# Three fp32r products for the expert gate and up and for the feed-forward down, with split weights kept in SBUF

### What does this kernel compute?

```python
    def _L0_ffn_ref(hidden_states, w_gate, w1, w3, w2):
        E, TOPK, H, I = (8, 2, 256, 512)
        ...
        out = jnp.zeros_like(x)
        for e in range(E):
            h = jax.nn.silu(x @ w1[e]) * (x @ w3[e])
            out = out + h @ w2[e] * weights[:, e:e + 1]
    ...
    def _L1_ffn_ref(x, w_gate, w_up, w_down):      # 256 -> 1024 -> 256
        h = jax.nn.silu(jnp.einsum('bsh,hi->bsi', x, w_gate)) * jnp.einsum('bsh,hi->bsi', x, w_up)
        h_sparse = _sparsify_2to4(h)               # keeps the 2 largest of every 4
        return jnp.einsum('bsi,ih->bsh', h_sparse, w_down)
    ...
    x = x + 0.5 * _L0_ffn_ref(_layernorm(x, axis=-1), ...)
    x = x + _L0_attn_ref(...)
    x = x + 0.5 * _L0_ffn_ref(...)
    x = x + 0.5 * _L1_ffn_ref(...)
    x = x + _L1_attn_ref(...)
    x = x + 0.5 * _L1_ffn_ref(...)
```

### What does the change do?

The expert layer keeps a high and a low part of gate and up of all experts. ScalarE writes the high parts, VectorE the low ones in the place of the loaded weights, three experts ahead of the items; x is split for every item. Eleven small buffers now lie in tensors that are no longer needed when the items begin. In the feed-forward layer down is three fp32r products too, with h and its weights split; the turn of h now stands between gate and up of the second half, down follows one tile behind, and VectorE splits the first part of the gate weights. Cut to its core:

```diff
 # expert layer
+        w_hi = {n: sp.sb(f"w_{n}_hi", [P, EXPERTS * KD, INNER], F32R) for n in ("gate", "up")}
+        w_lo = {n: sp.sb(f"w_{n}_lo", [P, EXPERTS * KD, INNER], F32R) for n in ("gate", "up")}
...
 # VectorE
+            def split_weights(e):
+                for n, name in enumerate(("gate", "up")):
+                    own = slice(e * KD, (e + 1) * KD)
+                    dve.wait_ge(q["w_hi_done"], 2 * e + n + 1)
+                    nc.vector.tensor_tensor(w_lo[name][:, own, :], f32(w_lo[name][:, own, :]), f32(w_hi[name][:, own, :]),
+                                            ALU.subtract).then_inc(q["w_lo_done"], 1)
+            def low_x(i):
+                dve.wait_ge(q["xT_done"], i + 1)
+                nc.vector.tensor_tensor(xT_lo[i % 2][:], xT_ps[:, 0:D].rearrange("p (k n) -> p k n", k=KD), f32(xT_hi[i % 2][:]),
+                                        ALU.subtract).then_inc(q["xT_lo_done"], 1)
...
+            for e in range(SPLIT_AHEAD):
+                split_weights(e)
+            low_x(0)
             for i in range(ITEMS):
+                if i + 1 < ITEMS:
+                    low_x(i + 1)
                 product(i)
                 if i:
                     weigh(i - 1)
+                if i + SPLIT_AHEAD < EXPERTS:
+                    split_weights(i + SPLIT_AHEAD)
...
 # ScalarE
+            def high_weights(e):
+                act.wait_ge(expert_loaded[e], 48)
+                for name in ("gate", "up"):
+                    own = slice(e * KD, (e + 1) * KD)
+                    nc.scalar.copy(w_hi[name][:, own, :], f32(w_lo[name][:, own, :])).then_inc(q["w_hi_done"], 1)
...
+            for e in range(SPLIT_AHEAD):
+                high_weights(e)
             copy_x(0)
             for i in range(ITEMS):
...
+                if i + SPLIT_AHEAD < EXPERTS:
+                    high_weights(i + SPLIT_AHEAD)
...
 # TensorE
             def project(i, e, name, bank, done):
                 for k in range(KD):
-                    last = nc.tensor.matmul(bank[:].unsqueeze(1), xT[i % 2][:, k, :], w_in[name][:, bass.ds(e * KD + k, 1), :],
-                                            start=(k == 0), stop=(k == KD - 1))
+                    own = bass.ds(e * KD + k, 1)
+                    last = matmul3(nc, bank[:].unsqueeze(1), (xT_hi[i % 2][:, k, :], xT_lo[i % 2][:, k, :]),
+                                   (w_hi[name][:, own, :], w_lo[name][:, own, :]), start=(k == 0), stop=(k == KD - 1))
...
 # feed-forward layer, GpSimd
-            for n, c in w_parts:
-                if n == "gate":
-                    split_low(pool, nc.gpsimd, n, c)
+            split_low(pool, nc.gpsimd, "gate", 1)
+            pool.wait_ge(down_loaded, 64)
+            pool.wait_ge(w_dn_hi_done, 1)
+            nc.gpsimd.tensor_tensor(w_dn_lo[:], w_dn[:], f32(w_dn_hi[:]), ALU.subtract).then_inc(w_dn_lo_done, 1)
...
 # VectorE (h_low: hT_lo = hT_ps - hT_hi, one half of a tile)
                 product(t, 0)
+                if t >= 2:
+                    add(t - 2)
+                if t:
+                    for c in range(2):
+                        h_low(t - 1, c)
+                product(t, 1)
                 if t < LAST:
                     x_low(t + 1)
-                if t >= 2:
-                    add(t - 2)
                 if t + 2 < TT:
                     normalize(t + 2)
-                product(t, 1)
...
 # ScalarE
                 silu(t, 1)
+                if t == 0:
+                    act.wait_ge(down_loaded, 64)
+                    nc.scalar.copy(w_dn_hi[:], w_dn[:]).then_inc(w_dn_hi_done, 1)
+                else:
+                    turned(t - 1)
                 act.wait_ge(h_done, 2 * t + 2)
                 if t:
                     act.wait_ge(sparse, t)
                 nc.scalar.activation(mag[:], h[t % 2][:], ACT.Abs).then_inc(mag_done, 1)
-                if t:
-                    turned(t - 1)
...
 # TensorE
-                    last = nc.tensor.matmul(out_ps[:], hT[:, k, :], w_dn[:, k, :], start=(k == 0), stop=(k == KF - 1))
+                    last = matmul3(nc, out_ps[:], (hT_hi[:, k, :], hT_lo[:, k, :]), (w_dn_hi[:, k, :], w_dn_lo[:, k, :]),
+                                   start=(k == 0), stop=(k == KF - 1))
...
             for t in range(TT):
-                ups(t, 0)
+                gate(t, 0)
+                up(t, 0)
                 if t < LAST:
                     turn_x(t + 1)
-                if t >= 2:
-                    down(t - 2)
-                ups(t, 1)
+                gate(t, 1)
                 if t:
                     turn_h(t - 1)
-            down(LAST - 1)
+                up(t, 1)
+                if t:
+                    down(t - 1)
```

More of the change, by code:

```diff
@@ L171 @@
 AHEAD = 4
+SPLIT_AHEAD = 3
 def moe_layer(nc, xres, stats, ident, route, w_gate, w1, w3, w2, rows, sums, pool_dma, tag):
@@ L190, in moe_layer @@
         wg = sp.sb("w_gate", [P, KD, EXPERTS])
-        w_in = {n: sp.sb(f"w_{n}", [P, EXPERTS * KD, INNER]) for n in ("gate_up", "up")}
+        w_hi = {n: sp.sb(f"w_{n}_hi", [P, EXPERTS * KD, INNER], F32R) for n in ("gate", "up")}
+        w_lo = {n: sp.sb(f"w_{n}_lo", [P, EXPERTS * KD, INNER], F32R) for n in ("gate", "up")}
         w_dn = sp.sb("w_down", [P, EXPERTS * KI, D])
@@ L222, in moe_layer @@
         slot_w = sp.sb("slot_w", [P, COLS])
[L224 to L229, removed]
+        later = xnT[:].rearrange("p k n -> p (k n)")
+        g = [later[:, b * INNER:(b + 1) * INNER] for b in range(2)]
+        h = [later[:, (2 + b) * INNER:(3 + b) * INNER] for b in range(2)]
+        later = xn[:].rearrange("p t d -> p (t d)")
+        hT = [later[:, b * KI * P:(b + 1) * KI * P].rearrange("p (k n) -> p k n", k=KI) for b in range(2)]
+        y = [later[:, 2 * KI * P + b * D:2 * KI * P + (b + 1) * D] for b in range(2)]
+        xg = [sp.sb(f"x_rows{b}", [P, D])[:] for b in range(2)]
+        xg += [later[:, 2 * KI * P + b * D:2 * KI * P + (b + 1) * D] for b in range(2, 4)]
+        later = in_row[:].rearrange("p a n -> p (a n)")
+        xT_hi = [later[:, b * D:(b + 1) * D].rearrange("p (k n) -> p k n", k=KD) for b in range(2)]
+        xT_lo = [later[:, (2 + b) * D:(3 + b) * D].rearrange("p (k n) -> p k n", k=KD) for b in range(2)]
         gate_ps = [sp.ps(f"gate{b}", [P, BANK]) for b in range(2)]
@@ L242, in moe_layer @@
                  "row_done", "send_done", "slots_done", "expert_done", "token_done", "slot_w_done",
-                 "x_turned", "xT_done", "gate_done", "up_done", "silu_done", "h_done", "h_turned",
+                 "x_turned", "xT_done", "xT_lo_done", "w_hi_done", "w_lo_done", "gate_done", "up_done", "silu_done", "h_done", "h_turned",
                  "hT_done", "out_done", "y_done")
@@ L256, in _ @@
             for e in range(EXPERTS):
-                for name, src in (("gate_up", w1), ("up", w3)):
-                    sync.dma_start(w_in[name][:, e * KD:(e + 1) * KD, :], src[e].rearrange("(k p) n -> p k n", p=P)
+                for name, src in (("gate", w1), ("up", w3)):
+                    sync.dma_start(f32(w_lo[name][:, e * KD:(e + 1) * KD, :]), src[e].rearrange("(k p) n -> p k n", p=P)
                                    ).then_inc(expert_loaded[e], 16)
@@ L441, in copy_x @@
                     act.wait_ge(q["up_done"], i - 1)
-                nc.scalar.copy(xT[i % 2][:], xT_ps[:, 0:D].rearrange("p (k n) -> p k n", k=KD)).then_inc(q["xT_done"], 1)
+                nc.scalar.copy(xT_hi[i % 2][:], xT_ps[:, 0:D].rearrange("p (k n) -> p k n", k=KD)).then_inc(q["xT_done"], 1)
             def silu(i):
@@ L508, in turn_x @@
                 if i:
-                    pe.wait_ge(q["xT_done"], i)
+                    pe.wait_ge(q["xT_lo_done"], i)
                 for k in range(KD):
@@ L515, in project @@
                 for k in range(KD):
-                    last = nc.tensor.matmul(bank[:].unsqueeze(1), xT[i % 2][:, k, :], w_in[name][:, bass.ds(e * KD + k, 1), :],
-                                            start=(k == 0), stop=(k == KD - 1))
+                    own = bass.ds(e * KD + k, 1)
+                    last = matmul3(nc, bank[:].unsqueeze(1), (xT_hi[i % 2][:, k, :], xT_lo[i % 2][:, k, :]),
+                                   (w_hi[name][:, own, :], w_lo[name][:, own, :]), start=(k == 0), stop=(k == KD - 1))
                 last.then_inc(q[done], 1)
             def gate(i, e):
-                pe.wait_ge(q["xT_done"], i + 1)
+                pe.wait_ge(q["xT_lo_done"], i + 1)
                 if i >= 2:
                     pe.wait_ge(q["silu_done"], i - 1)
-                project(i, e, "gate_up", gate_ps[i % 2], "gate_done")
+                project(i, e, "gate", gate_ps[i % 2], "gate_done")
             def up(i, e):
@@ L558, in _ @@
                     pe.wait_ge(expert_loaded[i], 48)
+                    pe.wait_ge(q["w_lo_done"], 2 * (i + 1))
                 gate(i, e)
@@ L1327, in sparse_ffn_layer @@
         w_dn = sp.sb("w_down", [P, KF, D])
```

(63 more changed lines are left out.)

### What does the profiler show before the change?

One profiled execution on the slowest core, in us unless ns is written; L12 is line 12 of the kernel. 1 busy time (PEld: TensorE's weight loads), 2 busy tenths in 40 slices (PEclk: granted clock), 3 DMA queues, 4 the chain that ended last, 5 costly groups with the idle time before them and its releaser, 6 DMA issues. The chain is left out here.

```text
span 1659.6 us, 24358 instructions
## 1 busy us (share of the span) xinstructions
PE 1454.4 (88%) x7712; PEld 1014.0 (61%) x7712; DVE 1085.8 (65%) x1948; ACT 847.5 (51%) x1206; POOL 487.5 (29%) x407
## 2 busy tenths in 40 slices
PE   3999589999999976997697887899999999998697
PEld 2566443333333344664486776788887887887586
DVE  4122499999999843121676766787877778877475
ACT  1222227777777731221433767576666675765332
POOL 1344220000000112443100104756655656565100
PEclk7999769999999976999799989999999999999799
DMA  8522211111111028222201012222222222221200
GB/s 296 145 45 45 56 27 20 26 27 27 27 27 27 5 75 299 47 47 44 92 1 39 20 38 87 90 83 89 96 77 96 76 91 93 82 91 39 76 1 26
DMA packets 83007, 111.79 MB, mean 67 GB/s; under 512 B 11904, under 2 KB 60800, under 8 KB 82912
## 3 DMA queue, kind: packets, MB, share of 16 engines
q1 hardware_dynamic: 73152, 96.05, 19.3%
q0 software_dynamic: 9376, 14.16, 4.8%
q10 hardware_dynamic: 384, 0.39, 0.1%
HBM read 89.99 MB, written 11.93 MB: 61 GB/s over the span
## 5 line engine op out<-in xcount | busy, mean ns | idle before, releaser
L923 DVE TENSOR_REDUCE attn_max_chunks<-attn_scores 128x1 f32<-128x512 f32 x488 | 305.4, 684 | 22.9 <-PE attn_scores L1174 22.8
L1085 ACT ACTIVATE attn_probs<-attn_scoresT 128x1024 f32<-128x1024 f32 x256 | 248.0, 1022 | 111.9 <-PE attn_scoresT L1190 111.6
L1174 PE MATMUL attn_scores<-attn_k_picks,attn_q_group 64*128 64x512 f32 x488 | 185.8, 461 | 11.1 <-DVE attn_max_chunks L923 2.3
L1174 PEld LDWEIGHTS attn_scores<-attn_k_picks,attn_q_group 64*128 64x128 f32 x488 | 84.7, 189 | 172.6 <-DVE attn_max_chunks L923 163.9
L1605 DVE SCALAR_TENSOR_TENSOR ssm_scan_x<-ssm_scan_proj,ssm_w_conv,ssm_scan_x 128x1023 f32<-128x1023 f32 (+2 forms) x96 | 123.0, 1282 | 81.8 <-ACT ssm_scan_x L1600 75.4
L401 DVE TENSOR_TENSOR moe_h<-moe_silu,moe_up 128x512 f32<-128x512 f32 x46 | 31.6, 688 | 189.9 <-PE moe_up L516 189.9
L1190 PE MATMUL attn_scoresT<-attn_q_group,attn_k_picks 64*128 64x512 f32 x512 | 152.2, 435 | 3.2 <-ACT attn_probs L1085 3.2
L1202 PE MATMUL attn_o<-attn_probs,attn_v_group 128*32 128x512 f32 x1024 | 137.3, 608 | 0.4 <-ACT attn_probs L1085 0.3
L62 PE MATMUL ssm_scan_proj<-ssm_xnT_hi,ssm_w_in_hi 128*128 128x512 f32 x256 | 109.4, 427 | 23.7 <-DVE ssm_scan_x L1605 21.7
L448 ACT ACTIVATE moe_silu<-moe_gate 128x512 f32<-128x512 f32 x46 | 27.5, 598 | 200.9 <-PE moe_gate L516 200.9
L286 POOL DMA_INDIRECT moe_sums<-moe_y,moe_token x46 | 72.7, 1580 | 165.7 <-DVE moe_y L410 160.0
(11 more groups left out here) (339 smaller groups left out, 3092.4 us busy)
## 6 DMA issues: line engine op xcount, KB each, us to landing
ssm_cum_all<-ssm_cums SPq DMA_DIRECT2D x32, 512.0 KB, 3.8
ssm_scan_exp_cum<-ssm_cums SPq DMA_DIRECT2D x32, 512.0 KB, 3.7
moe_w_gate_up<-in_moe_w SPq DMA_DIRECT2D x16, 512.0 KB, 11.1
moe_w_up<-in_moe_w SPq DMA_DIRECT2D x16, 512.0 KB, 11.1
moe_w_down<-in_moe_w SPq DMA_DIRECT2D x16, 512.0 KB, 11.5
ssm_w_in<-in_in_w SPq DMA_DIRECT2D x64, 128.0 KB, 2.6
ssm_scan_w_out<-in_out_w SPq DMA_DIRECT2D x8, 512.0 KB, 3.8
moe_sums<-main_residual SPq DMA_DIRECT2D x2, 1024.0 KB, 5.6
```

Of the source, the lines that this page charges most:

```text
L923: return nc.vector.tensor_reduce(rmaxc[:, half, place:place + 1], chunk_bank(g, n), AX_X, ALU.max).then_inc(reduced, 1)
L1085: nc.scalar.activation(probs[s % 2][:, 2 * pair:2 * pair + 2, :], st_ps[pair][:], ACT.Exp, scale=SCALE).then_inc(exp_done, 1)
L1174: nc.tensor.matmul(chunk_bank(g, n), qs[b][head_rows(j), t * P:(t + 1) * P], kz[b][head_rows(j), j % 2, c * BANK:(c + 1) * BANK], start=Tr ...
```

### What were the times without the change?

| what | value |
|---|---|
| time, median of 3 runs | 1663.79 us (1658.72 to 1665.37) |
| profiled execution: time, span | 1661.38 us, 1659.6 us |
| granted TensorE clock, mean | 0.938 |
| busy over the span: PE / DVE / ACT / POOL | 88% / 65% / 51% / 29% |
| items of the first expert layer, 43 to 185 us: PE / DVE / ACT busy | 135.75 / 26.94 / 30.87 us of 142 |
| items of the second, 640 to 783 us: PE / DVE / ACT busy | 137.73 / 26.94 / 32.53 us of 143 |
| add of an item's rows in DRAM, from issue to landing, median | 3.8 us |

### What was predicted before the run?

TensorE was taken to set the pace of the expert layers, with nothing won back in the feed-forward layers. 1663.8 - 33 (expert items) + 2 (late first items) + 2 (feed-forward) = 1635 us, between 1624 and 1651.

### Did it help?

About level: a run takes 0.35% less time than it did.

| | before | after |
|---|---|---|
| time, median of 12 runs each | 1664.32 us (1658.72 to 1667.72) | 1659.68 us (1652.80 to 1663.65) |
| ratio | | 0.9965, 95% interval 0.9953 to 0.9977 |
| profiled execution, time and span | 1661.38 and 1659.6 us | 1659.09 and 1657.3 us |
| granted TensorE clock, mean | 0.938 | 0.925 |

A forecast was written before the change was run, and what follows sets the result against it.

The forecast's parts named there:

- shorter products in the expert layers shorten the span: Expert layers: TensorE nearly always busy and setting the loop's pace; 0.72 us less per item, 33 us over 46 items.
- the 1.36 us for six products: Expert layers: two contracted tiles of 512 columns as three fp32r products each take 1.36 us at full clock, against 1.72.
- late first items: Expert layers: first item up to 1 us later in each layer, as VectorE splits three experts just ahead of it.
- The feared other side: Expert layers: register-picked weights hold each of twelve products to 0.29 us, losing the 0.72 us gain; 1667 us in all.
- the feed-forward layers at +1 us each: Feed-forward layers: nothing won back; a longer chain from the turn of h through sparsify costs 1 us a layer.
- about 9.8 forecast: Feed-forward layers: chain from turn of h through sparsify of about 9.8 us, said to be longer than the earlier first period.
- the forecast's terms, 1.0, 1.4, 1.8 and 6.24 us: Feed-forward chain: turn 1.0, up 1.4, product and magnitude 1.8, sparsify over 6.24 us after the magnitude began.
- the sum changed nothing outside the edited layers: Whole kernel: the sum held only expert and feed-forward terms, 1663.8 - 33 + 2 + 2, with none for attention or state-space.

### Why was the prediction wrong?

The prediction was 1635 us, a gain of 29; measured were 1659.68 us, a gain of 4.6 (ratio 0.9965, 0.9953 to 0.9977). The main cause: the gain in the expert layers is real, 27.1 us in the traces, and was given back in two places that the sum didn't hold, 17.6 us in the feed-forward layers and 8.3 us in attention.

- **That shorter products in the expert layers shorten the span was right; the size, 33 us, was somewhat too large.** The two layers went from 182.8 and 181.9 us to 169.2 and 168.4. The mis-sized term is the 1.36 us for six products, taken from the feed-forward layer, where they start 0.227 us apart; in the expert layer they start 0.23 to 0.24 apart, about 1.40 us, and an item takes 5.20 us and not 5.10. That is 0.62 us for each of 46 items, 28.5 us; the 1.4 us down to the measured 27.1 is about what the forecast had allowed for late first items, 2 us.
- **The feared other side, address work in TensorE's sequencer that would hold each product to 0.29 us, did not happen**: 0.23 to 0.24 us with weights picked by a register.
- **The step that failed first: the feed-forward layers at +1 us each.** They lost 9.4 and 8.2 us. The forecast priced the steady tiles, and those came out as forecast or better: 9.70 us a tile against about 9.8 forecast and 10.06 before. (That was partly luck: the forecast's terms, 1.0, 1.4, 1.8 and 6.24 us, add up to 10.4, or to 9.4 when the magnitude, which stands in the last two, is counted once; nor is 9.8 longer than the 10.24 us between the first two turns of h before, so the +1 us did not follow from them.) It did not price the split of the down weights at all, for its low part is one instruction on GpSimd, an engine that is idle there. It takes 4.76 us (795.57 to 800.33), and VectorE's first comparison of the first tile, which reads the magnitudes twice, starts 0.84 us into it and takes 4.47 us instead of 0.69. All of the layer hangs on that chain: TensorE is idle for 5.24 us and its next turn of h, 4.9 us later than before, takes 1.97 us instead of 1.09. With that instruction left out, and the high part read in place of the low one, the comparison took 0.69 us, the first turn came as early as before, the layers took 102.8 and 103.5 us, and the kernel 1650.2 us (ratio 0.9903). The Trainium skill, "SBUF — State Buffer", section "Who interferes with whom", says that a VectorE instruction with two SBUF inputs contends with a GpSimd instruction that reads SBUF; the trace agrees: the comparison ended 0.55 us after GpSimd's instruction did, in both layers. Nor was it that comparison alone: with the expert layers put back, the instruction held in the first feed-forward layer was VectorE's normalisation of x, with one tensor input: 4.44 us instead of 0.41, ending 0.15 us after GpSimd's. That GpSimd's instruction is the cause is shown by leaving it out; by which shared part it holds VectorE, no run here separates.
- What is left of the feed-forward loss, 2.2 to 2.9 us a layer without that instruction, was forecast as 1, and it lies at the end of the layer. From the last turn of h to the next layer it was 6.8 us before, 9.1 us in the changed kernel and 9.4 us with the instruction left out. With down one tile behind and not two, TensorE runs out of work 4.33 us before the last turn (1.01 before), that turn takes 1.97 us instead of 1.09, and most products of the last down start 0.21 us apart instead of 0.12. The shorter period gave nothing in return: first and last turn lay 67.65 us apart before and 67.85 us with the instruction left out, as the last turn had come only 7.37 us after the one ahead of it. That the order of down is the reason was not tested alone.
- **The other step that failed: the sum changed nothing outside the edited layers.** Attention, whose code is the same, took 426.1 us instead of 417.8. VectorE's loop there jumps back twice, and at each jump it waits 2.67 us for nothing that the profile names; TensorE, fed by VectorE, idles, and the granted clock is 0.72 and 0.79 in the stretches around, where it was 1.00. The cause is how many instructions stand ahead of the loop: the expert layer's splits are 39 more of VectorE's. 39 idle memsets in the kernel before, with nothing of the change, made the same two waits (2.68 and 2.73 us), took the loop of scores from 347.7 to 356.5 us and the kernel to 1673.4 us (ratio 1.0064, 1.0047 to 1.0081). 24 such memsets in the changed kernel, with the low part of down left out as well, took the waits away again, and the scores went back to 349.1 us; with the low part alone left out they had stayed at 356.7. The Trainium skill, "Runtime: NRT & Kernel Launch", section "Instruction fetch mechanics", says that an engine fetches its instructions in blocks of 256, holds two (TensorE more), and stalls at a taken jump to a block that it no longer holds. By that rule a loop of 279 instructions fits in two blocks or needs three, by where it begins. The runs agree: waits with the loop at instruction 451 of VectorE's compiled program, none at 412 and at 475, and some ten packets more on one instruction queue whenever the two waits are there (55 to 58 with two waits, 48 with one, 45 and 46 with none). Where the block boundaries lie was not read. Counted in 256s from the first instruction of the compiled program, each of the three loops would cross one boundary only, at 512, so the count must begin elsewhere. What the runs show is that the place of the loop decides; the blocks are the page's explanation of it.
- With both causes away, the low part of down left out and the loop shifted, the kernel took 1646.3 us, ratio 0.9878 (0.9855 to 0.9901): 20 us under the kernel before, of the 29 forecast. It computes other values, so it shows where the forecast gain went and is not a kernel to use.
- **Open:** the state-space layer took from 659.2 to 671.7 us in these kernels, though its code is the same in all. In the two slowest, the new expert layers alone (669.3) and the new feed-forward layers alone (671.7), TensorE itself waits 3.34 and 5.54 us on "issue" once. These two kernels also have 61 and 60 packets on the other instruction queue, where the six others have 50 or 53 and no such wait. That looks like the same thing in TensorE's program, but no run tested it. It is the largest part of why the two halves of the change do not add up: alone they made 0.9943 and 1.0115, together 0.9965.

### What carries over to other kernels?

A split that is handed to an idle GpSimd is free only if nothing that VectorE does beside it is on the path; look in the trace for the VectorE instruction that suddenly takes as long as GpSimd's (here a comparison with two tensor inputs, and in one run a normalisation with one). Added instructions move every real loop behind them in the instruction stream: when an untouched layer gets slower, look for "issue" waits one pass apart and count the loop's length, before you blame the clock; a few idle instructions ahead are a cheap test, in either direction. Count the work at a layer's first tile as well as in its period, as the period here got shorter while the layer got longer.

### What did the runs show of the hardware?

- A wait of VectorE at a jump back or at the entry of its attention loop, with no engine named, took 2.62 to 2.73 us each time: nine of them in five kernels, none in the other three. In attention the loss is larger than the wait: two waits are 5.4 us and the scores lost 8.7 (8.8 with the memsets), the rest falling in the stretch at half clock afterwards, in which the 512-column product of the scores takes 0.79 us instead of 0.39.
- Setting the slot of the loop's head in the program brought such a wait at the loop's entry: 2.68 us at 280.89. Two waits became one, and the kernel gained next to nothing (1658.9 against 1659.7 us).
- GpSimd's subtraction over 128 x 2048 elements held a VectorE comparison (4.47, 4.43 and 4.44 us instead of 0.69) and once a VectorE normalisation (4.44 us instead of 0.41), each until GpSimd's had ended. The kernel before gives a hint of it: two splits of the up weights, begun beside GpSimd's split of gate, took 2.93 us, where two such splits took 2.07 us in the changed kernel while GpSimd stood idle.
- Three fp32r products of 128 x 512 start 0.69 us apart as a group where one fp32 product took 0.86 (two of them 1.72 us in the kernel before); for 256 columns the three take 0.36 us (839.29 to 839.65 in the changed kernel's feed-forward layer) against 0.43 of one fp32 product (four of them, down of an expert item, took 1.73 us in the kernel before).
